# The residual of a two-layer block: from TensorE transposes to a VectorE block turn, a trip through the output's rows and a VectorE add

### Which function is being tuned?

```python
x1 = x + einsum('bct,bcd->bdt', x, w0[n])                 # first layer, 32x32 per sample
gate = x1 @ Wg + (x1 @ Ag[n]) @ Bg[n]
up   = x1 @ Wu + (x1 @ Au[n]) @ Bu[n]
h    = silu(gate) * up
out  = x1 + h @ Wd + (h @ Ad[n]) @ Bd[n]                  # the residual is x1
```

### Which lines change?

ScalarE no longer copies x1 to `xT`, and TensorE no longer transposes it in `down`. VectorE transposes x1's 32x32 blocks out of PSUM into `x1_blk` (`x1_turn`, two buffers); SyncE writes these in four transfers per group to out's rows, waits, and reads the rows back as `x1_tok` (`move_x1`); VectorE adds them as it evicts y (`final`, before on ScalarE). One x1 group gets a PSUM bank of its own (`spare_ps`). At the start, VectorE fills its diagonals ahead of the constants, TensorE takes `l0` earlier and the index spread later, and one dummy matmul moves. The ranks of the adapters are laid out adapter by adapter, and `b_raw` is loaded by eight transfers of one adapter instead of two, for each half of the hidden size.

```diff
-    WARM, WARM_MORE = 6, 2
+    WARM, WARM_MORE = 7, 1
...
+    TURN_AT = {1: (0,), 2: (1, 2), 3: (3,)}
...
-        xT = sb("xT", [P, G, K, P])
+
+        x1_blk = sb("x1_blk", [P, 2, SG, C, K])
+        x1_tok = sb("x1_tok", [P, G, D])
...
 
 
-        x1T_banks = [y_ps[0], y_ps[1], gate_ps[1], side_ps] + [gate_ps[g % 2] for g in range(GU, G)]
-
-        OUT_ORDER = [2, 3, 0, 1, 4, 5, 6, 7]
-
-        def x1T_taken(g):
-            return OUT_ORDER.index(g) + 1
...
 
-        def load_b(eng, c, m):
-
-            cols = slice(m * I + c * CH, m * I + (c + 1) * CH)
-            eng.dma_start(b_raw[:, c, m], B_all[:, 0:R, cols].rearrange("n r i -> r n i")).then_inc(b_in[c], 16)
+        def load_b(eng, c, n):
+
+            eng.dma_start(b_raw[n * R:(n + 1) * R, c],
+                          B_all[n, 0:R, 0:2 * I].rearrange("r (m i) -> r m i", m=2)[:, :, c * CH:(c + 1) * CH]
+                          ).then_inc(b_in[c], 16)
 
...
-            for m in range(2):
-                load_b(sp, 0, m)
+            for n in range(N):
+                load_b(sp, 0, n)
...
+            def move_x1(g):
+
+                sp.wait_ge(x1_blk_ready, g + 1)
+                for a in range(SG):
+                    sp.dma_start(out_tok[g].rearrange("(b i) (a e) -> a i b e", b=SG, a=SG)[a],
+                                 x1_blk[a * C:(a + 1) * C, g % 2].rearrange("p b j k -> p b (j k)")
+                                 ).then_inc(x1_out[g], 16)
+                sp.wait_ge(x1_out[g], 16 * SG)
+                sp.dma_start(x1_tok[:, g], out_tok[g]).then_inc(x1_tok_in[g], 16)
+
...
             for g in range(GU):
+                move_x1(g)
+            for g in range(GU):
                 gather_bd(g + GU)
                 store(g)
+                for n in L0_AFTER.get(g, ()):
+                    move_x1(n)
...
-            def x1_out(g):
-                act.wait_ge(x1_lo_ready, g + 1)
-                act.activation(xT[:, g], x1T_ps(g), ACT.Copy).then_inc(xT_ready, 1)
-
...
+                act.activation(a_hi[:, m], a_raw[:, m].rearrange("p n k r -> p k n r"), ACT.Copy
                                ).then_inc(a_hi_ready, 1)
...
-
-            def final(g):
-                act.wait_ge(y_done, g + 1)
-                if g >= 2:
-                    act.wait_ge(out_sent[g % 2], 16 * (g // 2))
-                act.activation(out_sb[:, g % 2], y_ps[g % 2][:, out_cols(g)], ACT.Copy).then_inc(out_ready, 1)
...
-                if j == 0:
...
                     ad_round(g + 1)
-                for n in L0_AFTER.get(g - 1, ()):
...
-                    pe.wait_ge(xT_ready, x1T_taken(g - 2))
+                    pe.wait_ge(x1_blk_ready, g - 1)
...
-                    if j > 0:
-                        pe.wait_ge(xT_ready, x1T_taken((None, 2, 6, 7)[2 * u + t]))
+                    if u > 0:
+                        pe.wait_ge(x1_blk_ready, GU + 3 + t)
...
                 ranks(j, 1)
 
-            def residual(g):
-                pe.wait_ge(xT_ready, (g // GU + 1) * GU)
-                if g >= 2:
-                    pe.wait_ge(out_ready, g - 1)
-                by_k = y_ps[g % 2][:, out_cols(g)].rearrange("q (p k) -> q k p", k=K)
-                for k in range(K):
-                    pe.matmul(by_k[:, k], xT[:, g, k], ident[:], is_transpose=True,
-                              start=(k == 0), stop=False, skip_group_check=True)
-
             def down_tiles(g, ps, lhs, ts, start, stop):
 
...
             def down(g, ts):
                 if ts[0] == 0:
-                    residual(g)
+                    if g >= 2:
+                        pe.wait_ge(out_ready, g - 1)
+                    else:
+                        pe.wait_ge(x1_blk_ready, g + 1)
                     pe.wait_ge(ad_hi_ready, g + 1)
                     pe.wait_ge(ad_lo_ready, g + 1)
                 at = 0 if g % 2 == 0 else LR
-                return down_tiles(g, y_ps[g % 2][:, 0:LR + D], slice(at, at + LR + D), ts, False, ts[-1] == KK - 1)
+                return down_tiles(g, y_ps[g % 2][:, 0:LR + D], slice(at, at + LR + D), ts, ts[0] == 0, ts[-1] == KK - 1)
 
             def rank_turn(g):
...
+                if g == 0:
+                    pe.wait_ge(x1_blk_ready, GU)
                 if g >= 1:
                     pe.wait_ge(xd_hi_ready, g)
...
             warm(WARM)
             turn_x(0)
+            l0(0)
             turn_x(1)
-            l0(0)
-            spread_idx()
             l0(1)
             warm(WARM_MORE)
             turn_x(2)
+            l0(2)
             turn_x(3)
-            l0(2)
             l0(3)
+            spread_idx()
             warm(WARM_MORE)
             rank_in(0)
...
             first = [adapters(ENG.DVE, g) for g in DVE_DIAG]
-            dve.memset(own[:], 0.0).then_inc(dve_step, 1)
-            dve.wait_ge(dve_step, 1)
-            for s in range(SG):
-                last = dve.memset(own[s * C:(s + 1) * C, s:s + 1], 1.0)
-            last.then_inc(own_ready, 1)
...
+            def x1_turn(g):
+
+                if g >= 2:
+                    dve.wait_ge(x1_out[g - 2], 16 * SG)
+                dve.transpose(x1_blk[:, g % 2].rearrange("p b j k -> p k b j"),
+                              x1T_ps(g).rearrange("p k (b i) -> p k b i", i=C)).then_inc(x1_blk_ready, 1)
+
...
-                dve.tensor_tensor(a_lo[:, m], a_raw[:, m].rearrange("p n k r -> p k r n"), a_hi[:, m].bitcast(F32),
+                dve.tensor_tensor(a_lo[:, m], a_raw[:, m].rearrange("p n k r -> p k n r"), a_hi[:, m].bitcast(F32),
...
             for g, ns in zip(DVE_DIAG, first):
                 diagonal(dve, g, ns)
+            dve.memset(own[:], 0.0).then_inc(dve_step, 1)
+            dve.wait_ge(dve_step, 1)
+            for s in range(SG):
+                last = dve.memset(own[s * C:(s + 1) * C, s:s + 1], 1.0)
+            last.then_inc(own_ready, 1)
...
             x1_lo(0)
             x1_lo(1)
-            table_mask()
             a_rest(0)
             a_rest(1)
             x1_lo(2)
             x1_lo(3)
+            table_mask()
             ranks_place(0)
             weight_lo(0, 0)
...
                     weight_lo(0, j + 2)
                     weight_lo(1, j + 2)
                     b_rest(j + 2)
+                for g in TURN_AT.get(j, ()):
+                    x1_turn(g)
...
                 hidden_lo(j)
 
+            def with_x1(g, y):
+
+                dve.wait_ge(x1_tok_in[g], 16)
+                return dve.tensor_tensor(out_sb[:, g % 2] if g < G - 1 else last_part[:], y, x1_tok[:, g], ALU.add)
+
+            def final(g):
+                dve.wait_ge(y_done, g + 1)
+                if g >= 2:
+                    dve.wait_ge(out_sent[g % 2], 16 * (g // 2))
+                with_x1(g, y_ps[g % 2][:, out_cols(g)]).then_inc(out_ready, 1)
+
...
                 if g + 1 < G:
                     ad_rest(g + 1)
+                for n in L0_AFTER.get(g - 1, ()):
+                    x1_turn(n)
                 if g - 1 in RANKS_AFTER:
                     ranks_place(RANKS_AFTER[g - 1])
                     ranks_lo(RANKS_AFTER[g - 1])
                 rank_lo(g - 1)
+                final(g - 1)
                 if g + 1 < G:
                     bd_rest(g + 1)
...
             rank_place(G - 1)
+            with_x1(G - 1, y_ps[(G - 1) % 2][:, out_cols(G - 1)]).then_inc(last_part_ready, 1)
             rank_lo(G - 1)
```

More of the change, by code:

```diff
@@ L82, in cond_resid_kernel @@
         a_raw = sb("a_raw", [P, 2, N, K, R])
-        a_hi = sb("a_hi", [P, 2, K, R, N], F32R)
-        a_lo = sb("a_lo", [P, 2, K, R, N], F32R)
+        a_hi = sb("a_hi", [P, 2, K, N, R], F32R)
+        a_lo = sb("a_lo", [P, 2, K, N, R], F32R)
         xt = sb("xt", [P, 2, 2, HT])
@@ L112, in cond_resid_kernel @@
         side_ps = bank("side_ps")
+        spare_ps = bank("spare_ps")
         xdT_ps = side_ps[:, 0:P]
@@ L143, in cond_resid_kernel @@
         x1_lo_ready = sem("x1_lo_ready")
-        xT_ready = sem("xT_ready")
+        x1_blk_ready = sem("x1_blk_ready")
+        x1_out = [sem(f"x1_out{g}") for g in range(G)]
+        x1_tok_in = [sem(f"x1_tok_in{g}") for g in range(G)]
         a_hi_ready = sem("a_hi_ready")
@@ L198, in group @@
             return slice((g % GU) * P, (g % GU + 1) * P)
-        x1T_banks = [y_ps[0], y_ps[1], gate_ps[1], side_ps] + [gate_ps[g % 2] for g in range(GU, G)]
-        OUT_ORDER = [2, 3, 0, 1, 4, 5, 6, 7]
-        def x1T_taken(g):
-            return OUT_ORDER.index(g) + 1
+        x1T_banks = [y_ps[0], y_ps[1], spare_ps, side_ps] + [gate_ps[g % 2] for g in range(GU, G)]
         def x1T_ps(g):
@@ L261, in _ @@
             load_w(sp, Wu, 1, 1)
-            for m in range(2):
-                load_b(sp, 1, m)
+            for n in range(N):
+                load_b(sp, 1, n)
             sp.dma_start(ad_raw[:], A_down).then_inc(ad_in, 16)
@@ L372, in x1_hi @@
                 act.activation(xs_hi[:, :, group(g)], x1T_ps(g), ACT.Copy).then_inc(x1_hi_ready, 1)
-            def x1_out(g):
```

(31 more changed lines are left out.)

### What does the profiler show before the change?

The page is one execution under the profiler, slowest core; times in us unless marked ns, Lnnn a source line. Parts: engine busy times, 40 slices in busy tenths (PEclk is TensorE's granted clock), DMA queues, the critical chain, the costliest instruction groups (busy, mean ns, idle before and its releaser), DMA issues.

```text
span 118.9 us, 2000 instructions
## 1 busy us (share of the span) xinstructions
PE 114.9 (97%) x639; PEld 102.4 (86%) x639; DVE 62.2 (52%) x131; ACT 57.2 (48%) x114; POOL 18.7 (16%) x69
## 2 busy tenths in 40 slices
PE   6999999999999999999999999999999999999991
PEld 6899888888888889999999888888888889999980
DVE  1756997875699957336372525433242334324311
ACT  2276969957789572454372354422442242242220
POOL 4788002700000042232003004000000000000000
PEclk9999999999999999999999999999999999999999
DMA  3999999173000001002022110000000000001101
GB/s 103 298 330 242 306 252 314 45 229 142 0 0 0 3 8 44 0 0 66 22 70 68 44 44 0 0 6 0 0 0 0 0 0 0 0 3 47 44 24 64
DMA packets 6235, 8.38 MB, mean 70 GB/s; under 512 B 978, under 2 KB 4178, under 8 KB 6226
## 3 DMA queue, kind: packets, MB, share of 16 engines
q1 hardware_dynamic: 5794, 7.74, 22.4%
q10 hardware_dynamic: 432, 0.52, 1.3%
HBM read 7.21 MB, written 1.05 MB: 69 GB/s over the span
## 4 chain that ended last, share of the span: by engine, by line
PE 93%; DVE 2%; DMA 1%; issue 1%; DVEq 1%; ACT 0%; ACTq 0%
PE y_ps L653 8%; PE y_ps L652 8%; PE y_ps L651 8%; PE gate_ps L588 6%; PE gate_ps L594 6%; PE up_ps L590 6%; PE gate_ps L590 6%; PE up_ps L588 6%; PE up_ps L594 6%; PE up_ps L605 3%; PE up_ps L604 3%; PE gate_ps L604 3%; PE gate_ps L605 3%; PE up_ps L603 3%; PE gate_ps L603 3%; PE gate_ps L541 2%
## 5 line engine op out<-in xcount | busy, mean ns | idle before, releaser
L822 DVE TENSOR_TENSOR sg<-up_ps,sg 128x512 f32<-128x512 f32 x16 | 11.1, 692 | 22.0 <-PE up_ps L605 19.2
L651 PE MATMUL y_ps<-wdx,hT_hi 128*128 128x320 f32 (+1 forms) x64 | 20.8, 324 | 0.0
L653 PE MATMUL y_ps<-wdx,hT_lo 128*128 128x320 f32 (+1 forms) x64 | 19.7, 308 | 0.0
L652 PE MATMUL y_ps<-wdx,hT_hi 128*128 128x320 f32 (+1 forms) x64 | 19.6, 307 | 0.0
L426 ACT ACTIVATE hT_hi<-sg 128x512 fp32r<-128x512 f32 x16 | 10.1, 628 | 19.5 <-DVE sg L822 19.5
L353 POOL COPY ad_grp<-ad_raw 128x128 f32 x32 | 9.9, 353 | 51.7 <-DVE wdx L808 43.8
L826 DVE TENSOR_TENSOR hT_lo<-sg,hT_hi 128x512 fp32r<-128x512 f32 x16 | 11.0, 689 | 5.3 <-ACT hT_hi L426 5.3
L420 ACT ACTIVATE sg<-gate_ps 128x512 f32<-128x512 f32 x16 | 9.6, 598 | 8.2 <-PE gate_ps L605 6.5
L652 PEld LDWEIGHTS y_ps<-wdx,hT_hi 128*128 128x128 f32 x64 | 12.1, 189 | 0.0
L651 PEld LDWEIGHTS y_ps<-wdx,hT_hi 128*128 128x128 f32 x64 | 12.1, 188 | 0.0
L653 PEld LDWEIGHTS y_ps<-wdx,hT_lo 128*128 128x128 f32 x64 | 12.0, 188 | 0.0
(11 more groups left out here) (121 smaller groups left out, 212.3 us busy)
## 6 DMA issues: line engine op xcount, KB each, us to landing
w_raw<-in_Wg SPq DMA_DIRECT2D x4, 256.0 KB, 6.4
w_raw<-in_Wu SPq DMA_DIRECT2D x4, 256.0 KB, 7.2
b_raw<-in_B_all SPq DMA_DIRECT2D x4, 256.0 KB, 8.2
bd_raw<-in_B_all SPq DMA_DIRECT2D x32, 32.0 KB, 2.3
w_raw<-in_Wd SPq DMA_DIRECT2D x2, 512.0 KB, 3.9
out_dram<-out_sb SPq DMA_DIRECT2D x8, 128.0 KB, 1.7
ad_raw<-in_A_down SPq DMA_DIRECT2D x1, 512.0 KB, 10.6
x_sb<-in_x SPq DMA_DIRECT2D x1, 512.0 KB, 11.4
```

What stands on the lines that cost most here:

```text
L651: pe.matmul(ps, hT_hi[:, t, group(g)], hi, start=(start and t == ts[0]), stop=False, skip_group_check=True)
L652: pe.matmul(ps, hT_hi[:, t, group(g)], lo, start=False, stop=False, skip_group_check=True)
L653: mm = pe.matmul(ps, hT_lo[:, t, group(g)], hi, start=False, stop=(stop and t == ts[-1]), skip_group_check=True)
L822: dve.tensor_tensor(sg[:, j % 2], up_ps[j % 2][:], sg[:, j % 2], ALU.mult).then_inc(h_ready, 1)
```

### What were the times without the change?

| what | value |
|---|---|
| median of 3 runs | 120.91 us (120.63 to 122.74) |
| the profiled execution | 120.69 us, span 118.9 us |
| TensorE matmul busy | 114.9 us, 97% of the span; granted clock 0.998 |
| VectorE, ScalarE busy | 62.2 us (52%), 57.2 us (48%) |
| chain that ended last | TensorE 93%, VectorE 2%, transfers 1% |
| TensorE's first `l0`, first `main` (L588) | start 4.93 us, 12.12 us |
| first copy into `w0_diag` by VectorE (L319) | start 4.01 us |
| TensorE reads `w_lo` of tile 5, gate (L594) | 33.45 us |
| `down` of group 0 starts with its residual (L638) | 44.79 us |
| a store's issue (L281) | 0.36 us |
| Wd, a store: issue to landing, median | 3.9 us, 1.7 us |

### What was predicted before the run?

TensorE was taken to bound nearly the whole span. Minus 1.8 (residual), minus 0.6 (start), plus 2.0 (stops and turns) made minus 0.4, about 120.4 us, 8 times in 10 between 118.3 and 122.2 us.

### What happened to the run time?

Slower: a run takes 2.8% more time than it did.

The changed kernel took 124.17 us (median; 123.31 to 125.16), the kernel before 120.79 us beside it: ratio 1.0284, 95% interval 1.023 to 1.0338. It is slower by about 3.4 us. Medians are taken over all executions, ratios without those that fell into a slower state.

A forecast was written before the change was run, and what follows sets the result against it.

The forecast's parts named there:

- The wait: VectorE in tile 2, at the second turn there from about 27.2 us, stands nearly 5 us for group 0's write.
- the term of 1.8 us for TensorE's stops: Charge for VectorE's lag ahead of tile 5's weights and at the last hidden tile in down, start gain swallowed: 1.8 us.
- The stop forecast for the last hidden tile in `down`: VectorE's lag lasts through tiles 4 and 5 and shows again there; charged within 1.8 us for both places.
- the lost start gain of 0.6 us: At the start, main begins 0.5 to 0.8 us earlier, summed as minus 0.6; the later lag swallows it.
- The residual's saving: Around the residual on TensorE, a pair of transposes costs about 0.22 us; eight pairs give back 1.8 us.
- The faster start: VectorE's diagonals begin about 0.9 us earlier, TensorE loses a 0.49 us stall before l0; main begins 0.5 to 0.8 us earlier.
- Block turns that VectorE does ahead of splitting the rank products (`rank_lo`): On VectorE, turns placed ahead of rank_lo were charged 0.2 us.
- a wait that ends before 30 us: Faster case: SyncE's issues are short and VectorE's wait in tile 2 ends before 30 us, giving 118.5 us.
- The way to a slower outcome: Small scattered writes land about a microsecond later than a store's 1.7 us; waits for groups 0 and 1 lengthen stalls: 122.0 us.
- Sixteen issues of b loads instead of four: On SyncE, at an estimated 0.4 us each, some 3.8 us more, so Wd is issued at about 27.5 us.

### Why was the prediction wrong?

The forecast was 120.4 us, a change within 2% (0.4 us off the 120.91 us of before is 120.5, a small slip); the kernel takes 124.17 us, 2.8% more than before.

**The main cause.** VectorE executes in program order, and the block turn of group 2, put in tile 2, needs the buffer that group 0's write to out's rows must have left. That write is issued by SyncE behind all loads, sixteen gathers and Wd, at 28.93 us, and lands at 33.7. VectorE stands 5.4 us in front of the low halves of tile 5's weights, and TensorE, which had no stop there before, waits for them. With only that turn and the next placed one tile later, every transfer kept, the kernel took 120.31 us where the unedited one, beside it, took 125.29: the place of this wait costs 5.0 us. With two more buffers and the turns left in place it took 120.35 us.

**The wait was foreseen, its price was not.** The prediction had VectorE at the turn at 27.2 us and standing "for nearly 5 us"; it was 27.9 us and 5.4. The failing step is the term of 1.8 us for TensorE's stops. It put the landing at about 32 us and the low halves of tile 5's weights at 34.2; measured were 33.67 and 35.22. The stop in tile 5 cost 2.2 us in the trace where the clock held, and 4.3 us in another execution. The stop forecast for the last hidden tile in `down` did not come. The 1.8 us were to hold the lost start gain of 0.6 us as well, so the forecast had the kernel 1.2 us behind at the first `down`. It was 3.2 us behind where the clock held (48.01 against 44.79 us; 1.0 us from a late second tile, 2.2 from the stop) and 4.45 us in the other execution (49.24 us; 0.16 and 4.3).

**The clock was missing from the sum.** In the execution with the longer stop TensorE did nothing between 34 and 36 us, and from 36 to 38 the granted clock was 0.50, the lower level of 1.2 GHz; it was at 1.00 again between 40 and 42. Of the 4.3 us, about 2.5 are the wait itself and 1.8 were lost behind it. Seven of the eight executions of the changed kernel had a mean clock of 0.981 to 0.986; with the wait taken away by more buffers, by an earlier write or by a later turn, none of 40 executions was below 0.993. The Trainium skill, "TensorE: Matmul & The Clock Gate", section "What's actually happening", says that a monitor of the array's activity halves its clock after idleness; the trace agrees in that, 0.50 behind a stop of 2.32 us.

**The residual's saving was right.** Eight pairs of transposes at about 0.22 us were to give 1.8 us. Between two rank turns (TensorE's transposes of a group's rank products) with one pair and no stop, the changed kernel saved 0.23 us (106.33 to 110.19 us, before 103.88 to 107.97). From the start of the first `down` to the last rank turn but one, a stretch that held all eight pairs, it gained 1.2 us on the kernel before (it was 3.2 us behind at 48.01 us and 2.0 us behind at 114.06 us), and it lost about 0.6 us there to two short stops: about 1.8 us for eight.

**The faster start didn't pay.** Main, the first tile's matmuls, was to begin 0.5 to 0.8 us earlier, and began at 11.25 instead of 12.12 us. But Wu and b set the end of the first tile: TensorE waited 0.30 and 1.00 us there for ScalarE, which had waited 1.84 us for Wu and 0.46 us for b, and the second tile began at 17.23 instead of 16.23 us. Both starts change from execution to execution: over six traces with the new order main began between 11.21 and 12.89 us and the second tile between 15.43 and 17.23, over two with the old order at 11.71 and 12.12 and at 16.16 and 16.23. So neither a gain nor a loss of the new order is shown. While the stop in tile 5 is there, a faster start goes into the stop, since the write lands at about the same time (33.67 and 33.90 us): with the second tile at 16.39 instead of 17.23 us the stop was 2.32 instead of 1.24 us.

**Two small terms.** Block turns that VectorE does ahead of splitting the rank products (`rank_lo`) were priced at 0.2 us; the two stops before the rank products of groups 0 and 2 cost about 0.6 us (TensorE's stretch around them took 0.56 and 0.78 us, before 0.38 and 0.39). Not in the sum at all: at the end VectorE evicts group 6 (116.50 us) before it places group 7's ranks (116.84 us), which ScalarE's eviction left free before. VectorE's timeline at the end of the changed kernel:

```profile
116.50 0.42 DVE L881 TENSOR_TENSOR out_sb<-y_ps,x_tok 128x256 f32<-128x256 f32 x1 [1.53 <-PE y_ps L668]
116.84 0.28 DVE L823 TENSOR_TENSOR xd<-y_ps,own 128x128 f32<-128x128 f32 x1
```

TensorE's row that waits for it:

```profile
117.17 0.33 PE L660 MATMUL side_ps<-ident,xd 128*128 128x128 f32 x1 [0.36 <-DVE xd L823]
```

The last rank turn lies 3.11 us behind the one before it (114.06 to 117.17), where it was 2.59 (112.05 to 114.64): 0.5 us.

**The sum of two executions.** Where the clock held: second tile +1.0 (start and late loads), stop in tile 5 +2.2, residual -1.8, rank products +0.6, end +0.5, together +2.5 us, against +2.5 us between the spans (121.4 and 118.9). With the longer stop: +0.2, +4.3, -1.8, +0.6, +0.5, together +3.8 us, against +3.8 us (122.7 and 118.9). The first of these is the exception: seven of eight executions had the clock of the second. Without the stop, about 0.5 us of the residual's 1.8 are left (ratio 0.9961 with the turns one tile later): in that trace the end took 0.5, the rank products 0.4 and a second tile at 16.59 us 0.4.

**The other outcomes named.** For a wait that ends before 30 us the prediction gave 118.5 us: with the b loads in two transfers again it ended at 29.4 us, and the kernel took 119.84; the end and the rank products cost about 1.0 us there, of which the sum had 0.2. The way to a slower outcome was that each small write lands about a microsecond later than a store: the writes landed 1.6 us after their issue at the median, a store before 1.7. The first group's, right behind Wd, came late, its last one 3.3 us after its issue.

**Sixteen issues of b loads instead of four** were to put SyncE back by 3.8 us; they do so by 4.2 us. Alone, in the kernel before, they cost a ratio of 1.0048 (1.0012 to 1.0084). They matter through the wait: with b in two again the wait was 2.9 us, ended at 29.4 us, and the kernel took 119.84 us. The Trainium skill, "Perfetto Trace Analysis", section "What "DMA-bound" means", lists an issuing engine solid with transfer slices as a bound of its own; the trace agrees in part, the issues of the sixteen gathers fill about 7.9 of 12.18 us of SyncE while Wd and the moved blocks stand behind them.

Open: why the kernel with b in two is 0.5 us quicker with two buffers than with four (119.84 and 120.36 us, with intervals that overlap), and what makes Wu and b land at different times from one execution to the next.

### What carries over to other kernels?

When a wait for a transfer enters the order of an engine that also feeds TensorE, ask what stands behind it in that order, and work out the landing from the issuing queue's own backlog; moving the wait behind the next tile's weights, or two more buffers, was worth 5.0 and 3.8 us here. A stop of TensorE costs more than its length when the clock falls behind it, so a forecast in which TensorE stops should carry a second case at half clock. Work taken off a bounding engine must be checked at the end of the kernel, where the engine that takes it over has an order too.

### What did the runs show that was not expected?

- A stop of 1.24 us was followed by a granted clock of 1.00, one of 2.32 us by 0.50, back at 1.00 in the stretch from 40 to 42 us; the second took 2.1 us more, about half of it the longer stop.
- An earlier second tile did not help: one execution of the same kernel with its second tile 0.84 us earlier took 1.27 us longer (124.58 and 123.31 us). These are two executions, with the clock lower in the longer one.
- VectorE's turn of a 128x256 block out of PSUM took 0.41 to 0.46 us, hardly more than its 0.42 us for an addition of that size (`out_sb`, from PSUM).
- The issue of a b load took 0.59 us at the median for 256 KB and 0.42 us for 64 KB: a quarter of the data for seven tenths of the time.
